# Masking the key-value products: one VectorE operation per block becomes eight ScalarE operations

## The edit

`mask_kv` leaves DVE's program and goes into ACT's. DVE multiplied the two banks (128 partitions, 1024 elements each) by a 0/1 mask in one operation. ACT copies them head by head with a scale per partition: the mask of a head is the same for its 16 columns, so that one column of the mask serves as scale. Each of the eight operations takes 16 columns of eight images, 128 elements per partition. They stand in ACT's order after the copy of the first projection and ahead of the copies of the other two; the wait for the key-value products (`kv_done`) moves with them, as does the signal to PE (`kv_masked`).

```diff
+            def mask_kv(i):
+                if i == 0:
+                    act.wait_ge(consts, NCONST)
+                act.wait_ge(kv_done, i + 1)
+                if i >= 2:
+                    act.wait_ge(y_done, i - 1)
+                for head in range(HEADS):
+                    cols = slice(head * D, head * D + D)
+                    src = PS[:, KV_BANK:KV_BANK + 2, :].rearrange("p h (i c) -> p h i c", i=4)[:, :, :, cols]
+                    dst = KV[i % 2][:].rearrange("p i h c -> p h i c")[:, :, :, cols]
+                    m = nc.scalar.activation(dst, src, ACT.Copy, scale=mask[:, head, 0:1])
+                m.then_inc(kv_masked, 1)
...
-                for it in ring[slot][0]:
+                for it in ring[slot][0][:1]:
+                    copy_item(it)
+                if 1 <= slot <= BLOCKS:
+                    mask_kv(slot - 1)
+                for it in ring[slot][0][1:]:
                     copy_item(it)
...
-            def mask_kv(i):
-                v.wait_ge(kv_done, i + 1)
-                if i >= 2:
-                    v.wait_ge(y_done, i - 1)
-                src = PS[:, KV_BANK:KV_BANK + 2, :].rearrange("p h (i c) -> p h i c", i=4)
-                dst = KV[i % 2][:].rearrange("p i h c -> p h i c")
-                mb = mask[:].rearrange("p h d -> p (h d)").unsqueeze(1).to_broadcast([128, 8, 128])
-                mb = mb.rearrange("p (h i) c -> p h i c", h=2)
-                v.tensor_tensor(dst, src, mb, ALU.mult).then_inc(kv_masked, 1)
...
-                        if st == MASK_AT and 1 <= slot <= BLOCKS:
-                            mask_kv(slot - 1)
```

More of the change, by code:

```diff
@@ L58, in metaformer_block @@
     YROWS = BC + -BC % 16
-    MASK_AT, Y_AT = 3, 4
+    Y_AT = 4
     RESIDUAL_AT, STATS_AT, NORM_AT, SPREAD_AT = 1, 2, 6, 13
```

## What the kernel has to compute

```
attn = einsum('tbhnd,tbhmd->tbhnm', q, k) * scale
y    = einsum('tbhnm,tbhmd->tbhnd', attn, v)
```

## Where the time went without the edit

| | before |
|---|---|
| runs | 544.33 us median (542.35 to 544.41) |
| profiled execution, its own time | 544.11 us |
| its span, first to last instruction | 542.4 us |
| mean granted TensorE clock | 0.776 |
| busy: PE, DVE, ACT, POOL | 345.3, 400.4, 274.1, 221.6 us |

### One profiled run, no edit

One profiled execution on the slowest core, in us unless ns is written; L12 is line 12 of the kernel. 1 busy time (PEld: TensorE's weight loads), 2 busy tenths in 40 slices (PEclk: granted clock), 3 DMA queues, 4 the chain that ended last, 5 costly groups with the idle time before them and its releaser, 6 DMA issues.

```text
span 542.4 us, 10627 instructions
## 1 busy us (share of the span) xinstructions
PE 345.3 (64%) x2516; PEld 285.8 (53%) x2516; DVE 400.4 (74%) x1384; ACT 274.1 (51%) x581; POOL 221.6 (41%) x233
## 2 busy tenths in 40 slices
PE   2456654654644766254420499999999999999200
PEld 2233232432422534133320399999999999999200
DVE  4799999999999599998862356666666666666186
ACT  3436362554525435243230267666677777666073
POOL 3000000007274017374777145566666666666400
PEclk9877677776776576655555599999999999999855
DMA  6901000002121012121354222222222222221299
GB/s 180 274 15 17 16 15 16 16 15 61 41 59 42 9 21 68 42 65 45 98 181 124 74 55 77 71 69 71 71 77 64 76 71 67 70 69 50 68 351 303
DMA packets 62123, 43.05 MB, mean 79 GB/s; under 512 B 29057, under 2 KB 56745, under 8 KB 62096
## 3 DMA queue, kind: packets, MB, share of 16 engines
q1 hardware_dynamic: 53648, 28.85, 20.2%
q0 software_dynamic: 6720, 12.97, 7.6%
q10 hardware_dynamic: 1728, 0.94, 0.6%
HBM read 22.09 MB, written 19.91 MB: 77 GB/s over the span
## 4 chain that ended last, share of the span: by engine, by line
PE 43%; DVE 42%; issue 4%; ACT 3%; POOL 3%; DMA 3%; ACTq 1%; POOLq 0%; SPq 0%; DVEq 0%
PE PS L1172 18%; DVE U L892 7%; DVE VV L884 7%; DVE H_all L872 6%; PE PS L1162 6%; PE PS L1164 5%; PE PS L1163 5%; DVE stats L630 3%; DVE KV L708 3%; POOL by_expert L427 3%; PE PS L1149 2%; PE PS L1105 2%; DVE X L1006 2%; DVE spikes L902 2%; DVE X L1010 1%
## 5 line engine op out<-in xcount | busy, mean ns | idle before, releaser
L427 POOL DMA_INDIRECT by_expert<-XG,place x98 | 97.3, 993 | 197.7 <-DVE place L794 169.3
L443 POOL DMA_INDIRECT by_token<-osp,target x112 | 119.5, 1067 | 89.9 <-DVE osp L976 55.9
L1172 PE MATMUL PS<-w_now,hid 128*128 128x128 f32 x896 | 108.8, 275 | 0.0
L1172 PEld LDWEIGHTS PS<-w_now,hid 128*128 128x128 f32 x896 | 104.8, 192 | 0.0
L560 ACT ACTIVATE hid<-PS,b1c 128x256 f32<-128x256 f32 x224 | 88.2, 480 | 5.1 <-PE PS L1164 2.9
L1162 PE MATMUL PS<-rows_high,w_high 128*128 128x256 f32 x224 | 69.1, 308 | 0.9 <-DVE rows_low L960 0.3
L1164 PE MATMUL PS<-rows_high,w_low 128*128 128x256 f32 x224 | 64.1, 286 | 0.0
L1163 PE MATMUL PS<-rows_low,w_high 128*128 128x256 f32 x224 | 64.0, 286 | 0.0
L566 ACT ACTIVATE w_now<-W_s 128x512 f32 x56 | 35.6, 635 | 54.5 <-PE PS L1172 45.5
L1042 PE MATMUL PS<-xT,wT 128*128 128x392 f32 x96 | 54.4, 693 | 0.7 <-ACT xT L488 0.7
L954 DVE CAST w_high<-H_all 128x512 fp32r x56 | 24.1, 431 | 40.0 <-PE PS L1164 38.7
(11 more groups left out here) (156 smaller groups left out, 570.7 us busy)
## 6 DMA issues: line engine op xcount, KB each, us to landing
rows_in<-by_expert SPq DMA_DIRECT2D x56, 130.0 KB, 2.1
X<-in_x SPq DMA_DIRECT2D x7, 448.0 KB, 6.3
out<-X SPq DMA_DIRECT2D x7, 448.0 KB, 5.9
xT<-by_token SPq DMA_DIRECT2D x3, 896.0 KB, 7.5
H_all<-in_L_ffn_W SPq DMA_DIRECT2D x1, 2048.0 KB, 10.3
by_token<-osp,target POOLq DMA_INDIRECT x112
H_all<-by_token SPq DMA_DIRECT2D x2, 896.0 KB, 11.4
W_s<-by_token SPq DMA_DIRECT2D x2, 896.0 KB, 11.7
```

Source lines behind the costliest of these rows:

```text
L427: pool.indirect_dma_start(by_expert, bass.IndirectOffsetOnAxis(ap=place[g % SENDING][:, k, r:r + 1], axis=0), XG[g % SENDING][:, r, :], No ...
L443: pool.indirect_dma_start(by_token, bass.IndirectOffsetOnAxis(ap=target[b][:, a:a + 1], axis=0), rows_out[b][:, a, :], None, bounds_check= ...
L1172: m = pe.matmul(PS[:, 4 + b % 2, a * 128:a * 128 + 128], hid[b % 2][:, hb, a * 128:a * 128 + 128], w2_now[b % 2][:, hb * C:hb * C + C], st ...
```

## Forecast, written ahead of the run

DVE was taken to bound the slots: five slots with the square root's path give 2.37 us, nine full slots 9.81, slots 12 and 16 nothing, together 12.2, so 544.1 - 12.2 = 531.9 us, range 527 to 539.5.

## On the chip

The edit saved 1.7% of the run time.

The changed kernel takes 534.36 us in the median of four runs (533.39 to 535.23), the kernel before 543.40 beside it: a ratio of 0.983, with a 95% interval of 0.980 to 0.987. That is 9.0 us less; forecast were 12.2, as 531.9 in a range of 527 to 539.5. The profiled execution took 533.68 us with a span of 531.9, so 10.4 us less than the one that the forecast rests on.

What follows compares the result with a forecast made beforehand.

Steps and rivals of the forecast that it cites:

- What bounds the slots: Slots up to the last mask: they go at DVE's pace, busy 203.30 of 219 us; ACT has 120 us free.
- 1.09 us for each mask, 14 slots: DVE's masked step: removing a mask saves 1.49 - 0.40 = 1.09 us, in all slots but 12 and 16, before ACT's delays.
- Nothing in slots 12 and 16: Gate's first operation there: DVE waits for PE's logits whether it masked or not, so the gain is 0.
- The path to the square root: Slots with a normalisation: ACT's mask, two copies and square root delay DVE's reciprocal, 4.19 us after the first copy's end.
- a spacing of 0.29: ACT's mask: eight operations starting 0.29 us apart, the last taking 0.39, 2.45 us in all.
- the hand-offs: Gaps between ACT's operations up to the reciprocal: 0.07 us behind a wait on the same engine, 0.04 elsewhere.
- the rival of the clock: TensorE's clock alternates in the slots: 2 us either way on each case, 530 to 534; no separate chance.
- The path of 4.19 us: First copy's end to DVE's reciprocal: mask 2.45, two copies of 0.59, square root 0.30, plus hand-offs.
- The end moves with DVE: POOL's 38 scatters and the expert loop behind them: DVE's gain reaches their release, moving everything after some 12 us earlier.
- Slower on ACT: Rival: ACT's mask operations 0.39 or 0.46 us apart, gain 8.4 or 5.5, total 535.7 or 538.6; chance 0.18.
- cover for everything: Rival: PE and ACT run further ahead, all 14 slots give 1.09: 15.3 us, total 528.8; chance 0.14.
- no gain at the end: Rival: POOL's run starts late for another reason, time stays 544; chance 0.08, shared with a spacing near 0.58.

Runs made afterwards that it cites:

- the square root first: The changed kernel with ACT's square root moved ahead of the copies of the k and v projections, behind the mask: 530.94 us, ratio 0.974.
- the first trace: First profiled execution of the changed kernel, against the kernel before: 533.68 us; its slots gained 9.7 us.
- the second trace: The changed kernel run once more without edit: median 533.89 us, ratio 0.984; the profiled execution took 530.71 us.
- both traces of before: The kernel before, unedited, profiled twice: 544.11 us for the execution the forecast rests on; the repeat run measured 546.75 us.
- both reorderings: The changed kernel with square root ahead of k and v copies, and slots 12 and 14's logits ahead of projection and key-value products: 529.41 us, ratio 0.972.

## Looking back

### Why the prediction was right

- *What bounds the slots: right.* With DVE's operation back the gain is gone (0.998), with 32 us more on ACT most of ACT's work stays hidden.
- *1.09 us for each mask, 14 slots: right, a little high.* The masked pair less the same pair afterwards is 1.09 us in slots 2, 4, 6, 7 and 9, but 1.01 in slots 1, 3, 5 and 14. In the former line 617 (0.16 us) stands ahead of the mask in the same gap, so that the mask starts later; the forecast took its one pair from slot 7 and read past that operation. And not every slot kept the whole: slots 7 and 13 gave 0.7. There two waits stand that were 0.1 us at most before, in both traces of the changed kernel; here the first:

```profile
98.82 0.36 DVE L897 TENSOR_TENSOR U<-VV,OM 128x196 f32<-128x196 f32 x1 [0.46 <-DVE VV L889]
...
189.21 1.09 DVE L713 TENSOR_TENSOR X<-PS,X 128x896 f32<-128x896 bf16 x1 [0.35 <-PE PS L1098]
```

Slot 13's is for PE's turned rows; what slot 7's is for, behind DVE's own operation, stays open.
- *Nothing in slots 12 and 16: right at equal clock.* Slot 12 has 18.79 us before and in the trace with the square root first, at the lower level in both, and 16.72 with and without an operation on DVE at the higher. The 1.84 that it gained in the first trace is its clock's. From slot 16's start to POOL's release it is 14.6 us in both kernels.
- *The path to the square root: right in its place, its size too large by 0.9 us.* The mask took 2.17, not 2.45, and what stands behind it overlaps. So slots 2 and 4 gained 0.54 and 0.94, not -0.61 and 0.38. Of the 0.88, 0.28 is the mask's length, taken from a spacing of 0.29; nearly all the rest is the hand-offs, of which the one of 0.07 was taken from two copies whose data came just as the first ended (the product at 108.21, the copies' ends and starts at 108.17 and 108.24). On the spacing the trace decides against a rule: the Trainium skill, "ScalarE: Activation LUTs", What ACT_TABLE_LOAD costs, gives an ACTIVATE with one pointer operand an estimate of 186 + 93 + 0.833 x 128 = 386 ns, which the mask's 384 fits, and an overlap of about 93 ns between two, where these show 384 - 250 = 134. The operations out of SBUF in the earlier trace rows, 388 ns at 0.29 us, do have about that overlap.
- *Slots 9 and 14: wrong in the first trace, as the rival of the clock had it.* -2.67 in place of 0.51 and -0.50 in place of 1.09, 4.8 us in all, with slot 12's 1.8 against it. The forecast counted 2 us either way. What it had missed is that in slot 9 a lower clock counts twice: at the gate, and again at the square root, which stands behind copies that wait for PE. The path of 4.19 us had put that wait at nothing; in the second trace, with the logits at the higher level, it is still 1.03 and 0.72 us for the two copies, and the slot lost 0.41.
- *The end moves with DVE: right.* POOL's release 9.1 us, its last scatter 8.8. The 1.6 us behind it are mostly the clock's: from the last scatter to the end it is 241.8 us in both traces of before, 240.2 and 241.1 in those of after, and it is the shorter the sooner the clock rises behind that scatter (12.1 and 11.8 us before, 9.6 and 10.9 after). The kernel with both reorderings, whose mask is ACT's too, has 12.1 and 241.4. Of the 1.6, 1.1 arise ahead of the tenth product of the loop, and with PE kept busy ahead of the loop the tenth product came 1.6 sooner in the kernel with both reorderings. The other 0.5 arise behind the loop's last product and weren't traced.
- *Slower on ACT, cover for everything, no gain at the end:* none of these came. The rule of the Trainium skill ("ScalarE: Activation LUTs", Rules for kernel authors) that multiplication belongs on VectorE would have cost time here: the operation is dearer on ACT in engine time (34.7 us busy against 19.5), and the kernel is faster for it.
- *The size of the total is in part luck.* In the first trace slots 2, 4 and 12 gave some 3.5 us more than forecast, 9 and 14 4.8 less and the others 1.3 less, which leaves 9.7 of 12.2. In another execution of the same program the slots gave 13.3.

### What to carry to other kernels

Price an operation that leaves the bounding engine by the distance between its neighbours with and without it, slot by slot, and first look for the next wait in each slot: where one stands close behind, the gain goes into it. When work goes to an engine with room, the cost is not its length but what is queued behind it that the first engine needs in the same slot; that can often be moved ahead, as the square root was for some 3 us more (medians of 533.9 and 530.9). And once the bounding engine no longer needs a result, the order of the engine that makes it is free to be changed: the logits of slot 12 could come first only then.

### What the runs showed of the hardware

- ACT reads two PSUM banks in runs of 16 columns, 128 apart, at the price of a contiguous tile out of SBUF: 384 ns against 388, and 0.25 us from one to the next against 0.29.
- An operation on ACT whose wait is long over starts before its predecessor has ended (0.16 us here); one whose data came just as its predecessor ended started 0.07 behind it.
- The level of TensorE's clock in a slot differs between executions of one program. A gate-logit matmul took 0.122 or 0.224 us, and a slot of 14 us was up to 2.3 us longer for it. The nine runs of the changed kernel lie 4.9 us apart (530.71 to 535.59), the four with both reorderings, by which DVE waits less for PE, 1.3.
